# Copies of the rotated queries and keys split by need and shared between VectorE and ScalarE, with other PSUM banks for the raw scores

## The chip, the cores and the metric

The kernel runs on all eight cores of one Trainium2 chip. Each core computes half of the tokens of one of four sequences: core 2n takes the even tokens of sequence n, core 2n+1 the odd ones. The cores don't talk to each other. The metric is the device time in microseconds (us) of the slowest core. Below, PE is TensorE, DVE is VectorE, ACT is ScalarE, POOL is GpSimd and SP is SyncE.

## The reference, cut to what matters

The input has 4 sequences of 750 tokens with 64 channels. Three layers follow: a convolution over 16 tokens (735 tokens are left), a layer of linear attention with a decay, and a block with causal softmax attention and eight experts. The change lies in the softmax attention:

```
h = rmsnorm(x, ln1_w)
q = (h @ wq.T)  -> 4 heads of 16      k, v = (h @ wk.T), (h @ wv.T) -> 2 heads of 16
q = q * cos + rotate_half(q) * sin    k = k * cos + rotate_half(k) * sin
k, v = repeat(k, 2 heads), repeat(v, 2 heads)
scores = q @ k.T / sqrt(16), causal mask
att = softmax(scores);  y = att @ v;  x = x + y @ wo.T
flat = rmsnorm(x, ln2_w);  probs = softmax(flat @ router_w.T);  the best two of 8 experts
out = x + sum over the two experts of weight * (silu(flat @ w1.T) * (flat @ w3.T)) @ w2.T
```

## The kernel before

One core holds 368 tokens of its own, padded to 384, as three tiles of 128. It also computes the keys of the other parity, because its queries look at all tokens. Everything lies in SBUF. Each engine has its own program, written out by hand and run in order, and semaphores tie the engines together. PSUM has 8 banks of 512 fp32 numbers per partition, named by number in the code.

The softmax attention goes in these steps.

- **Rotation.** `rot` holds rotated queries, own keys and other keys. It is cut into two parts, `rot_hi` and `rot_lo`. Eight matmuls (L949) spread the parts over banks 4 and 5 (queries), 2 (own keys) and 3 (other keys), then `spread_done` fires. In each bank partitions 0 to 63 ("lower half") belong to one set of heads and 64 to 127 ("upper half") to the other: for queries the heads 0 and 2, and 1 and 3; for keys group 0 (heads 0 and 1) and group 1 (heads 2 and 3).
- **Copies to SBUF.** ACT copies the queries to `q_t` in two instructions of 64 partitions x 768 (L422), the lower half and then the upper half, and counts `q_ready`. DVE copies the keys to `k_t`, two of 64x768 (L643), group 0 and then group 1, and counts `k_ready`. ACT goes on with `of_expert` (L425), a constant that is needed much later.
- **Raw scores.** To subtract the maximum of each row, PE first computes the raw scores (`raw_scores`, L967, with the mask in L969) in eight pieces, `RAW`, called raw 0 to raw 7 here. Raw 0 to 3 are tile 2 of the queries (the last 128) for the heads 0, 1, 2, 3, with 768 keys each. Raw 4 is tile 1 for heads 0 and 1, 2 x 512. Raw 5 is tile 0 for heads 0 and 1, raw 6 tile 0 for heads 2 and 3, each 2 x 256. Raw 7 is tile 1 for heads 2 and 3. `RAW_BANK` says in which bank a piece begins; 768 and 1024 numbers take two banks. A piece waits until the last piece in its bank was read.
- **Maxima.** DVE reduces each piece in turn (`reduce_raw`, L654) and counts `raw_read`, called reduce 0 to 7 here. POOL cuts the maxima in two bf16 parts, PE turns them into rows in bank 3 (`max_row`, L983), and ACT copies the rows into `q_t` (L431, `max_rows_ready`), so that the next matmul subtracts the maximum. `GROUPS` orders this: row group 0 (tile 2, heads 0 and 1) needs two reduces, row group 1 (tile 2, heads 2 and 3) four.
- **Scores.** `score(0)` to `score(7)` (L995, L998) compute the scores transposed into the banks of `SCORE_BANK`, two banks each. ACT takes the exponential of each (L466, `probs`), and `times_v` (L1012) multiplies with the values. `score(n)` waits for its rows, and for its banks: until the exponential of the last score there is taken, or, where there was none, until the last raw piece there is read.

The part of PE's program that sets the order is: raw 0, raw 1, raw 2, raw 3, raw 4, `max_row(0)`, raw 5, `score(0)`, `max_row(1)`, raw 6, raw 7, `score(1)`, `score(2)`, `max_row(2)`, `score(3)`, `times_v(0)`, and so on. Four matmuls on zeros (L776) stand ahead of raw 0 to keep PE busy.

Of the kernel before, what the change touches and what calls it, by code (L numbers as in the profile page):

```python
# [18 lines left out]
W = 128 * TILES  # L19
# [13 lines left out]
STACK = 4 * HD  # L33
# [32 lines left out]
def audio_tower(nc, x_own, x_other, conv_c, norm_c, attn_c, out_c, w13, w2, out):  # L66
    f32, f32r, bf16 = mybir.dt.float32, mybir.dt.float32r, mybir.dt.bfloat16
    ALU, ACT, AX = mybir.AluOpType, mybir.ActivationFunctionType, mybir.AxisListType

    with ExitStack() as ctx:  # L70
        def sb(name, shape, dt=f32):
            return ctx.enter_context(nc.sbuf_tensor(name, shape, dt))

        def sem(name):
            return ctx.enter_context(nc.semaphore(name))
# [53 lines left out]
        q_t = sb("q_t", [128, NH, W], f32r)  # L129
        k_t = sb("k_t", [128, NKV, TILES, 2, 128], f32r)  # L130
# [30 lines left out]
        def bank(n, m=None):  # L161
            return psum[:, n, :] if m is None else psum[:, n:m, :]
# [22 lines left out]
        cent2_ready, sq2_ready, var2_done, ln2_done, rsn_ready, rsx_ready, xn2_ready, x2_ready = (  # L185
            sem(n) for n in ("cent2_ready", "sq2_ready", "var2_done", "ln2_done", "rsn_ready", "rsx_ready",
                             "xn2_ready", "x2_ready"))
        proj_done, v_done, rope_step, rot_ready, hi_ready, lo_ready, spread_made, spread_done, q_ready, k_ready, v_ready = (
            sem(n) for n in ("proj_done", "v_done", "rope_step", "rot_ready", "hi_ready", "lo_ready", "spread_made",
                             "spread_done", "q_ready", "k_ready", "v_ready"))  # L190

        raw_done, raw_read, max_step, max_parts_ready, max_t_done, max_rows_ready, last_rows_ready = (
            sem(n) for n in ("raw_done", "raw_read", "max_step", "max_parts_ready", "max_t_done", "max_rows_ready",
# [18 lines left out]
        SIDES = (OWN, OTHER)  # L212
# [15 lines left out]
        LATE = [(m, s, 256, 128) for m in range(TILES) for s in range(2)]  # L228
        PARTS = [LATE[:3], LATE[3:]] + [[(0, s, 0, 256), (1, s, 128, 128)] for s in range(2)]
        SCORE = [(0, 0), (0, 1), (1, 0), (1, 1), (2, 0), (3, 0), (2, 1), (3, 1)]  # L230
        SCORE_BANK = (6, 6, 4, 6, 4, 6, 4, 6)
        RAW_BANK = (0, 2, 4, 6, 0, 2, 4, 0)

        def raw_banks(n):
            i, heads = RAW[n]
            return range(RAW_BANK[n], RAW_BANK[n] + 1 + (len(heads) * 256 * (i + 1) > 512))

# [113 lines left out]
        def _(act):  # L351
# [66 lines left out]
            act.wait_ge(mean_done, 1)  # L418
            nc.scalar.activation(mean_rows[0:1], bank(7)[0:1, 0:W], ACT.Copy).then_inc(mean_ready, 1)
            act.wait_ge(spread_done, 1)  # L420
            for n in range(2):
                nc.scalar.activation(q_t[0:STACK].rearrange("p (a b) t -> p b a t", b=2)[:, n], bank(4, 6)[SIDES[n], :, 0:W],  # L422
                                     ACT.Copy).then_inc(q_ready, 1)
            act.wait_ge(out_in, 16)
            nc.scalar.activation(of_expert[:], part["of_expert"][OWN], ACT.Copy).then_inc(of_expert_made, 1)  # L425

# [34 lines left out]
            for n, (some, g) in enumerate(SCORE):  # L461
                if n == 1:
                    max_rows(1)
                act.wait_ge(score_done, n + 1)
                first = SCORE_BANK[n]
                nc.scalar.activation(probs[:, some, g], bank(first, first + 2).rearrange("p a t -> p (a t)")[:, 0:768],  # L466
# [46 lines left out]
        def _(v):  # L513
# [126 lines left out]

            v.wait_ge(spread_done, 1)
            for n in range(2):
                nc.vector.tensor_copy(k_t[0:STACK, n].rearrange("p m s t -> p s m t"),  # L643
                                      bank(2, 4)[SIDES[n], :, 0:W].rearrange("p s (m t) -> p s m t", t=128))\
                  .then_inc(k_ready, 1)


            def reduce_raw(n):
                i, heads = RAW[n]
                w = 256 * (i + 1)  # L650
                first = RAW_BANK[n]
                src = bank(first, first + 2).rearrange("p a t -> p (a t)")[:, 0:w * len(heads)]
# [116 lines left out]
        def _(pe):  # L769
# [182 lines left out]
            def raw_scores(n):  # L952

                i, heads = RAW[n]
                w = 256 * (i + 1)
                before = [k for k in range(n) if RAW_BANK[n] in raw_banks(k)]
                if before:

                    pe.wait_ge(raw_read, before[-1] + 1)
                for k, hh in enumerate(heads):  # L960
                    for c0 in range(0, w, 512):
                        cw = min(512, w - c0)
                        at = w * k + c0
                        place = bank(RAW_BANK[n] + at // 512)[:, at % 512:at % 512 + cw]
                        keys = k_t[:, hh // (NH // NKV)].rearrange("p m s t -> p (m s t)")[:, c0:c0 + cw]
                        diag = c0 + cw == w
                        nc.tensor.matmul(place, q_t[:, hh, 128 * i:128 * i + 128], keys, start=True, stop=not diag)  # L967
                        if diag:
                            last = nc.tensor.matmul(place[:, cw - 256:cw], eye_b[:], neg_q[:], start=False, stop=True)  # L969
                last.then_inc(raw_done, 1)  # L970

            def max_row(k):

                tiles, g, _ = GROUPS[k]
                pe.wait_ge(max_parts_ready, k + 1)
                if 1 <= k <= 2:
                    pe.wait_ge(max_rows_ready, k)
                elif k == 3:
                    pe.wait_ge(last_rows_ready, 1)
                for of_two in range(2):  # L980
                    for n, i in enumerate(tiles):
                        at = 128 * (len(tiles) * of_two + n)
                        last = nc.tensor.matmul(bank(ROW_BANK)[STACK:ROWS, at:at + 128],  # L983
                                                max_parts[:, i, 2 * g + of_two, :], eye_b[:], start=True, stop=True)
                last.then_inc(max_t_done, 1)

            def scores(n):
# [3 lines left out]
                for m, s, t0, w in PARTS[some]:  # L991
                    place = bank(SCORE_BANK[n] + at // 512)[:, at % 512:at % 512 + 2 * w]\
                        .rearrange("p (h t) -> p h t", h=2)
# [10 lines left out]
            def times_v(some, which=slice(None)):  # L1004

                pe.wait_ge(probs_ready, SCORE.index((some, NKV - 1)) + 1)
                starts = np.cumsum([0] + [2 * w for _, _, _, w in PARTS[some]]).tolist()
                for at, (m, s, t0, w) in list(zip(starts, PARTS[some]))[which]:
                    used = min(w, USED - t0)
                    for hh in range(NH):  # L1010
                        g, of_two = hh // 2, hh % 2
                        last = nc.tensor.matmul(bank(2 - some // 2)[HG * hh:HG * hh + HG, t0:t0 + used], v_aug[:, s, m, g, :],  # L1012
                                                probs[:, some, g, at + w * of_two:at + w * of_two + used],
                                                start=some % 2 == 0 and at == 0,
                                                stop=some % 2 == 1 and (m, s, t0, w) == PARTS[some][-1])
                return last
# [7 lines left out]
            def score(n):  # L1024
# [3 lines left out]
                if n in (4, 6):  # L1028
                    pe.wait_ge(last_rows_ready, n // 2 - 1)
                held = [k for k in range(n) if SCORE_BANK[k] == SCORE_BANK[n]]  # L1030
                if held:
                    pe.wait_ge(probs_ready, held[-1] + 1)
                else:
                    raws = [k for k in range(len(RAW)) if set(raw_banks(k)) & {SCORE_BANK[n], SCORE_BANK[n] + 1}]
                    pe.wait_ge(raw_read, raws[-1] + 1)
                scores(n)

            pe.wait_ge(x2_ready, 1)
            pe.wait_ge(q_ready, 1)
            pe.wait_ge(k_ready, 1)  # L1040
            raw_scores(0)
            pe.wait_ge(q_ready, 2)
            pe.wait_ge(k_ready, 2)
            for n in range(1, 5):
                raw_scores(n)
            max_row(0)
            raw_scores(5)
            score(0)
# [277 lines left out]
```

## Time and profile before

| | us |
|---|---|
| median of 3 runs | 76.67 (76.36 to 77.47) |
| the profiled execution | 76.83 |
| span of its slowest core (core 6) | 75.0 |
| PE busy | 64.9 (87%) |
| DVE busy | 41.7 (56%) |
| ACT busy | 37.0 (49%) |
| POOL busy | 14.2 (19%) |
| chain that ended last: PE | 60% of the span |
| chain: DVE | 13% |
| chain: DMA | 12% |
| chain: ACT | 5% |

All numbers of the trace are from core 6, in us from the start of its span. Busy shares are averages over stages that have different limits, so they don't say what a change in one stage is worth. The chain of work that ended last does: it is followed back from the last instruction, at each step to what released it. The rotation ends and the copies begin at 33.8 us, and `times_v(2)` begins at 48.7 us; the change lies between.

### The profile page before, as it was taken

The page shows a single profiled execution, that of the slowest core. Times are in us where ns is not written, and L with a number is a line of the kernel's source. Part 1 is how long each engine was busy: PE and PEld are TensorE (multiplying, and loading weights), DVE is VectorE, ACT ScalarE, POOL GpSimd, SP SyncE. Part 2 cuts the span into 40 slices and gives each one's busy share as a digit, 9 for nine tenths or more (in the row PEclk, how much of TensorE's full clock was granted, in tenths as well). Part 3 has the DMA queues.
Part 4 walks back from the last instruction along what each step waited for, and adds up shares of the span by engine and source line. Part 5 has one row for each costly group of instructions (what it writes and reads, how often), then busy time and mean ns, then how long its engine had stood idle before and what let it go on. Part 6 is the DMA issues. An engine that isn't in the chain of part 4 may idle for free.

```text
span 75.0 us, 1357 instructions; the slowest of 8 cores (73.9 to 75.0 us)
## 1 busy us (share of the span) xinstructions
PE 64.9 (87%) x510; PEld 41.2 (55%) x512; DVE 41.7 (56%) x116; ACT 37.0 (49%) x86; POOL 14.2 (19%) x31
## 2 busy tenths in 40 slices
PE   3992799999999999998889999997799699999900
PEld 1322375657788775953646777664446277364400
DVE  4494743903843204689999942134438965957420
ACT  3307001253533239559525566648565889864020
POOL 6960000070000000000022210000500006669000
PEclk9999758999999999999999999999999999999995
DMA  0979999999300000000000000000000000000002
GB/s 0 218 128 255 297 323 313 303 285 349 141 0 0 0 0 9 0 4 4 0 0 0 0 0 9 0 0 0 0 0 0 0 9 0 0 0 0 0 0 50
DMA packets 1670, 5.06 MB, mean 67 GB/s; under 512 B 320, under 2 KB 896, under 8 KB 1664
## 3 DMA queue, kind: packets, MB, share of 16 engines
q1 hardware_dynamic: 1520, 4.78, 22.3%
q10 hardware_dynamic: 144, 0.20, 0.9%
q8 instruction: 4, 0.07, 0.3%
q14 instruction: 2, 0.02, 0.1%
HBM read 4.88 MB, written 0.09 MB: 66 GB/s over the span
## 4 chain that ended last, share of the span: by engine, by line
PE 60%; DVE 13%; DMA 12%; ACT 5%; SPq 3%; issue 2%; DVEq 0%; ACTq 0%
DMA norm_t<-in_norm_c 12%; PE psum L1127 7%; PE psum L1159 5%; DVE neg_max L654 5%; PE psum L995 4%; PE psum L1012 4%; PE psum L789 3%; PE psum L1149 3%; DVE k_t L643 3%; PE psum L832 2%; PE psum L823 2%; PE psum L930 2%; PE psum L814 2%; SPq L299 2%; PE psum L998 2%
## 5 line engine op out<-in xcount | busy, mean ns | idle before, releaser
L789 PE MATMUL psum<-x_own_in,w_conv 128*64 128x192 f32 x32 | 7.9, 400 | 2.2 <-DVE w_conv L552 2.1
L1127 PE MATMUL psum<-flat,w_t 64*128 64x368 f32 x44 | 8.8, 492 | 0.0
L466 ACT ACTIVATE probs<-psum 128x768 f32<-128x768 f32 x8 | 6.2, 809 | 3.8 <-PE psum L995 2.0
L789 PE MATMUL psum<-x_other_in,w_conv 128*64 128x192 f32 x32 | 8.0, 401 | 0.0
L789 PEld LDWEIGHTS psum<-x_own_in,w_conv 128*64 128x64 f32 x32 | 4.7, 164 | 5.3 <-issue 2.7
L348 POOL TENSOR_TENSOR hid<-hid,route 128x368 f32<-128x368 f32 x6 | 5.8, 965 | 9.4 <-ACT route L494 9.3
L712 DVE TENSOR_TENSOR hid<-psum,silu 128x368 f32<-128x368 f32 x11 | 5.8, 538 | 2.7 <-ACT silu L506 2.5
L654 DVE TENSOR_REDUCE neg_max<-psum 128x1 f32<-128x768 f32 (+2 forms) x8 | 7.1, 953 | 0.1
L776 PE MATMUL psum<-idle 128*128 128x512 bf16 x14 | 5.5, 548 | 1.4 <-DVE idle L514 1.2
L336 POOL CAST max_parts<-neg_max 128x2 bf16<-128x2 f32 (+1 forms) x4 | 0.8, 191 | 25.2 <-DVE neg_max L654 25.2
L995 PE MATMUL psum<-q_t,k_t 128*128 128x256 f32 (+1 forms) x20 | 5.1, 361 | 0.3 <-DVE neg_max L654 0.3
L506 ACT ACTIVATE silu<-psum 128x368 f32<-128x368 f32 x11 | 5.0, 478 | 0.5 <-PE psum L1127 0.5
L1149 PE MATMUL psum<-weights_t,of_expert 64*128 64x368 f32 x11 | 5.3, 506 | 0.0
L967 PE MATMUL psum<-k_t,q_t 128*128 128x512 f32 (+1 forms) x16 | 4.8, 400 | 0.5 <-DVE k_t L643 0.5
L1127 PEld LDWEIGHTS psum<-flat,w_t 64*128 64x128 f32 x44 | 4.6, 185 | 1.0 <-issue 0.2
L789 PEld LDWEIGHTS psum<-x_other_in,w_conv 128*64 128x64 f32 x32 | 4.7, 164 | 0.0
L1159 PE MATMUL psum<-hid,w_t 128*64 128x368 f32 (+1 forms) x24 | 4.2, 460 | 0.0
L494 ACT ACTIVATE route<-psum 128x368 f32<-128x368 f32 x8 | 3.8, 472 | 0.7 <-PE psum L1149 0.7
L776 PEld LDWEIGHTS psum<-idle 128*128 128x128 bf16 x16 | 1.8, 126 | 4.0 <-issue 2.6
L995 PEld LDWEIGHTS psum<-q_t,k_t 128*128 128x128 f32 x20 | 3.4, 194 | 0.9 <-issue 0.7
L967 PEld LDWEIGHTS psum<-k_t,q_t 128*128 128x128 f32 x16 | 2.8, 195 | 1.3 <-issue 0.6
L969 PE MATMUL psum<-neg_q,eye_b 128*128 128x256 bf16 x12 | 3.3, 283 | 0.0
(165 smaller groups left out, 123.4 us busy)
## 6 DMA issues: line engine op xcount, KB each, us to landing
attn_t<-in_attn_c SPq DMA_DIRECT2D x1, 993.0 KB, 11.2
norm_t<-in_norm_c SPq DMA_DIRECT2D x1, 966.0 KB, 9.2
out_t<-in_out_c SPq DMA_DIRECT2D x1, 840.0 KB, 13.4
w_t<-in_w SPq DMA_DIRECT2D x1, 704.0 KB, 14.5
w_t<-in_w SPq DMA_DIRECT2D x1, 352.0 KB, 14.9
conv_t<-in_conv_c SPq DMA_DIRECT2D x2, 128.0 KB, 4.2
conv_t<-in_conv_c SPq DMA_DIRECT2D x1, 256.0 KB, 6.1
x_own_in<-in_x_own ACTq DMA_DIRECT2D x1, 196.0 KB, 2.9
```

The source lines that it names most:

```text
L348: nc.gpsimd.tensor_tensor(hid[:, m], hid[:, m], route[:, m], ALU.mult).then_inc(weighted_pool, 1)
L466: nc.scalar.activation(probs[:, some, g], bank(first, first + 2).rearrange("p a t -> p (a t)")[:, 0:768], ACT.Exp).then_inc(probs_ready, 1)
L506: nc.scalar.activation(silu[:, m % 3], bank(gate_bank(m))[:, 0:USED], ACT.Silu).then_inc(silu_ready, 1)
L654: nc.vector.tensor_reduce(neg_max[:, i, heads[0]:heads[-1] + 1], src.rearrange("p (h t) -> p h t", t=w), AX.X, ALU.max, negate=True).then_ ...
L712: nc.vector.tensor_tensor(hid[:, m], bank(up_bank(m))[:, 0:USED], silu[:, m % 3], ALU.mult)\
L776: nc.tensor.matmul(bank(n), idle[:, 0:128], idle[:], start=True, stop=True)
L789: last = nc.tensor.matmul(bank(n)[SIDES[s], 0:HALF], w_conv[:, j, :], x_in[s][:, HALF * n + j:HALF * n + j + HALF], start=(j == 0), stop=( ...
L967: nc.tensor.matmul(place, q_t[:, hh, 128 * i:128 * i + 128], keys, start=True, stop=not diag)
L995: last = nc.tensor.matmul(place, k_t[:, g, m, s, :], q_t[:, 2 * g:2 * g + 2, t0:t0 + w], start=True, stop=not diag)
L1127: last = nc.tensor.matmul(bank(place)[:, 0:USED], w13_t[SIDES[k], 128 * m:128 * m + 128], flat[SIDES[k], 0:USED], start=True, stop=True)
L1149: nc.tensor.matmul(bank(WEIGHT_BANK[m])[:, 0:USED], of_expert[:, 128 * m:128 * m + 128], weights_t[:], start=True, stop=True).then_inc(spr ...
L1159: done = nc.tensor.matmul(bank(1)[side, some], w2_t[:, m, :], hid[:, m, some], start=(m == 1), stop=last)
```

## The change

ACT's two copies of queries become four, and it also takes the other keys. First come the queries of tile 2 of the lower half (2 heads x 128), then the other keys of group 0 (384), then the same two for the upper half, and last the queries of tiles 0 and 1 (2 heads x 256) for each half. DVE copies only the own keys, 384 per group. Four counts take the place of two: `q_late_ready`, `q_ready`, `k_own_ready`, `k_other_ready`. PE waits for them in three steps. `RAW_BANK` and `SCORE_BANK` change. What PE, DVE and POOL compute, and its order, stays.

```diff
-        SCORE_BANK = (6, 6, 4, 6, 4, 6, 4, 6)
-        RAW_BANK = (0, 2, 4, 6, 0, 2, 4, 0)
+        SCORE_BANK = (6, 6, 0, 6, 4, 6, 4, 6)
+        RAW_BANK = (0, 6, 4, 0, 4, 2, 0, 4)
...
             act.wait_ge(spread_done, 1)
+
+            def take_queries(n, some, ready):
+                nc.scalar.activation(q_t[0:STACK].rearrange("p (a b) t -> p b a t", b=2)[:, n, :, some],
+                                     bank(4, 6)[SIDES[n], :, some], ACT.Copy).then_inc(ready, 1)
+
+            def take_other_keys(g):
+                nc.scalar.activation(k_t[0:STACK, g, :, 1, :], bank(3)[SIDES[g], 0:W].rearrange("p (m t) -> p m t", t=128),
+                                     ACT.Copy).then_inc(k_other_ready, 1)
+
+            late, early = slice(256, W), slice(0, 256)
             for n in range(2):
-                nc.scalar.activation(q_t[0:STACK].rearrange("p (a b) t -> p b a t", b=2)[:, n], bank(4, 6)[SIDES[n], :, 0:W],
-                                     ACT.Copy).then_inc(q_ready, 1)
+                take_queries(n, late, q_late_ready)
+                take_other_keys(n)
+            for n in range(2):
+                take_queries(n, early, q_ready)
...
             v.wait_ge(spread_done, 1)
             for n in range(2):
-                nc.vector.tensor_copy(k_t[0:STACK, n].rearrange("p m s t -> p s m t"),
-                                      bank(2, 4)[SIDES[n], :, 0:W].rearrange("p s (m t) -> p s m t", t=128))\
-                  .then_inc(k_ready, 1)
+                nc.vector.tensor_copy(k_t[0:STACK, n, :, 0, :], bank(2)[SIDES[n], 0:W].rearrange("p (m t) -> p m t", t=128))\
+                  .then_inc(k_own_ready, 1)
...
             pe.wait_ge(x2_ready, 1)
-            pe.wait_ge(q_ready, 1)
-            pe.wait_ge(k_ready, 1)
+            pe.wait_ge(q_late_ready, 1)
+            pe.wait_ge(k_own_ready, 1)
+            pe.wait_ge(k_other_ready, 1)
             raw_scores(0)
+            pe.wait_ge(q_late_ready, 2)
+            raw_scores(1)
+            pe.wait_ge(k_own_ready, 2)
+            pe.wait_ge(k_other_ready, 2)
             pe.wait_ge(q_ready, 2)
-            pe.wait_ge(k_ready, 2)
-            for n in range(1, 5):
-                raw_scores(n)
+            raw_scores(2)
+            raw_scores(3)
+            raw_scores(4)
             max_row(0)
             raw_scores(5)
             score(0)
```

ACT's program from the rotation's end to the first exponential, before (`mean_rows` is a row of means, L431 the copy of a row group):

```order
L419 ACTIVATE mean_rows<-psum 1x384 [waits mean_done,pool_made]
L422 ACTIVATE q_t<-psum 64x2x384 [waits spread_done]
L422 ACTIVATE q_t<-psum 64x2x384
L425 ACTIVATE of_expert<-out_t 64x1408 [waits out_in]
L431 ACTIVATE q_t<-psum 2x2x128 [waits max_t_done]
L466 ACTIVATE probs<-psum 128x768 [waits score_done]
```

And of the changed kernel:

```order
L419 ACTIVATE mean_rows<-psum 1x384 [waits mean_done,pool_made]
L423 ACTIVATE q_t<-psum 64x2x128 [waits spread_done]
L427 ACTIVATE k_t<-psum 64x3x128
L423 ACTIVATE q_t<-psum 64x2x128
L427 ACTIVATE k_t<-psum 64x3x128
L423 ACTIVATE q_t<-psum 64x2x256 x2
L437 ACTIVATE of_expert<-out_t 64x1408 [waits out_in]
L443 ACTIVATE q_t<-psum 2x2x128 [waits max_t_done]
L478 ACTIVATE probs<-psum 128x768 [waits score_done]
```

Two copies became six, in the order of the sum below, all of them ahead of `of_expert` and of the first row group.

PE's program from raw 2 to `max_row(0)`, before (512, 256 and the mask are one piece of 768; raw 4 is 512, mask, 512, mask; the last two rows are `max_row(0)`):

```order
L967 MATMUL psum<-k_t,q_t 128x512
L967 MATMUL psum<-k_t,q_t 128x256
L969 MATMUL psum<-neg_q,eye_b 128x256
L967 MATMUL psum<-k_t,q_t 128x512
L967 MATMUL psum<-k_t,q_t 128x256
L969 MATMUL psum<-neg_q,eye_b 128x256
L967 MATMUL psum<-k_t,q_t 128x512 [waits raw_read]
L969 MATMUL psum<-neg_q,eye_b 128x256
L967 MATMUL psum<-k_t,q_t 128x512
L969 MATMUL psum<-neg_q,eye_b 128x256
L983 MATMUL psum<-eye_b,max_parts 2x128 [waits max_parts_ready]
L983 MATMUL psum<-eye_b,max_parts 2x128
```

And of the changed kernel:

```order
L978 MATMUL psum<-k_t,q_t 128x512 [waits q_ready,k_other_ready,k_own_ready]
L978 MATMUL psum<-k_t,q_t 128x256
L980 MATMUL psum<-neg_q,eye_b 128x256
L978 MATMUL psum<-k_t,q_t 128x512 [waits raw_read]
L978 MATMUL psum<-k_t,q_t 128x256
L980 MATMUL psum<-neg_q,eye_b 128x256
L978 MATMUL psum<-k_t,q_t 128x512 [waits raw_read]
L980 MATMUL psum<-neg_q,eye_b 128x256
L978 MATMUL psum<-k_t,q_t 128x512
L980 MATMUL psum<-neg_q,eye_b 128x256
L994 MATMUL psum<-eye_b,max_parts 2x128 [waits max_parts_ready]
L994 MATMUL psum<-eye_b,max_parts 2x128
```

The matmuls stand in the same order. Raw 2 now waits for the last copy of queries. Raw 3 waits for the reduce of raw 0. The wait of raw 4, which had asked for one reduce (raw 0, in bank 0), asks for three (raw 2, in bank 4). What the orders don't show is a count: `score(0)`, whose banks 6 and 7 held raw 3 before and hold raw 1 now, asks for two reduces in place of four. Of the later ones, raw 6 asks for four reduces (three before), raw 7 for five, as before, `score(2)` for seven, as before, and `score(4)`, which had waited for an exponential, for all eight.

## Rows read from the trace of the kernel before

**Rows 1.** Cores: span from first to last instruction, mean granted clock of PE.

```profile
core 1: 73.9 us, clock 0.994
...
core 6: 75.0 us, clock 0.966
```

**Rows 2.** Chain that ended last, in order: start us, us, engine, tile, line.

```profile
34.82 0.96 DVE k_t L643
...
35.81 3.56 DVE neg_max L654 x4
```

**Rows 3.** Windows of core 6, PE alone: us, PE busy (x instructions), granted clock, DMA share, GB/s.

```profile
39.50:47.70 8.20, 8.19 (x95) 1.00 0.01 2
```

**Rows 4.** ACT's timeline: start us, us, engine, line, operation, out<-in, shapes.

```profile
33.00 0.48 ACT L419 ACTIVATE mean_rows<-psum 1x384 f32<-1x384 f32 x1
33.84 0.81 ACT L422 ACTIVATE q_t<-psum 64x768 fp32r<-64x768 f32 x1 [0.36 <-PE psum L949]
34.67 0.81 ACT L422 ACTIVATE q_t<-psum 64x768 fp32r<-64x768 f32 x1
35.39 1.36 ACT L425 ACTIVATE of_expert<-out_t 64x1408 fp32r<-64x1408 f32 x1
38.55 0.38 ACT L431 ACTIVATE q_t<-psum 2x256 fp32r<-2x256 f32 x1 [1.80 <-PE psum L983]
40.14 0.81 ACT L466 ACTIVATE probs<-psum 128x768 f32<-128x768 f32 x1 [1.22 <-PE psum L995]
40.98 0.38 ACT L431 ACTIVATE q_t<-psum 2x256 fp32r<-2x256 f32 x1
```

**Rows 5.** DVE's timeline, same columns; the x2 row begins with reduce 1.

```profile
33.20 0.54 DVE L638 TENSOR_TENSOR x<-psum,rsx 64x384 f32<-64x384 f32 x1
33.84 0.95 DVE L643 CAST k_t<-psum 64x768 fp32r<-64x768 f32 x1
35.81 0.96 DVE L654 TENSOR_REDUCE neg_max<-psum 128x1 f32<-128x768 f32 x1
36.69 1.81 DVE L654 TENSOR_REDUCE neg_max<-psum 128x1 f32<-128x768 f32 x2
39.28 1.22 DVE L654 TENSOR_REDUCE neg_max<-psum 128x2 f32<-128x1024 f32 x1
```

**Rows 6.** PE's timeline, same columns, from the matmuls on zeros to score(1).

```profile
33.94 0.81 PE L776 MATMUL psum<-idle 128*128 128x512 bf16 x3 [0.16 <-issue]
34.94 0.58 PE L967 MATMUL psum<-k_t,q_t 128*128 128x512 f32 x2 [0.18 <-DVE k_t L643]
35.37 0.28 PE L969 MATMUL psum<-neg_q,eye_b 128*128 128x256 bf16 x1
36.40 0.60 PE L967 MATMUL psum<-k_t,q_t 128*128 128x512 f32 x2
36.87 0.59 PE L967 MATMUL psum<-k_t,q_t 128*128 128x512 f32 x2
38.24 0.27 PE L983 MATMUL psum<-eye_b,max_parts 128*2 128x128 bf16 x2
39.51 0.59 PE L995 MATMUL psum<-q_t,k_t 128*128 128x256 f32 x3 [0.32 <-DVE neg_max L654]
40.04 0.27 PE L983 MATMUL psum<-eye_b,max_parts 128*2 128x128 bf16 x2
40.75 0.48 PE L967 MATMUL psum<-k_t,q_t 128*128 128x512 f32 x1
41.47 0.83 PE L995 MATMUL psum<-q_t,k_t 128*128 128x256 f32 x5
```

**Rows 7.** Windows of core 6, all engines: PE, PEld, DVE, ACT, POOL busy, clock, DMA, GB/s.

```profile
6.00:7.00 1.00, 0.00 (x0) 0.01 (x1) 0.78 (x3) 1.00 (x1) 0.00 (x0) 1.00 1.14 237
...
9.00:10.00 1.00, 1.00 (x10) 0.60 (x8) 0.93 (x5) 0.00 (x0) 0.00 (x0) 0.50 0.90 279
...
52.00:54.00 2.00, 1.23 (x9) 0.87 (x10) 1.25 (x5) 1.19 (x6) 0.61 (x1) 1.00 0.00 0
```

More of the change, by code:

```diff
@@ L187, in audio_tower @@
                              "xn2_ready", "x2_ready"))
-        proj_done, v_done, rope_step, rot_ready, hi_ready, lo_ready, spread_made, spread_done, q_ready, k_ready, v_ready = (
+        proj_done, v_done, rope_step, rot_ready, hi_ready, lo_ready, spread_made, spread_done, q_late_ready, q_ready, k_own_ready, k_other_ready, v_ready = (
             sem(n) for n in ("proj_done", "v_done", "rope_step", "rot_ready", "hi_ready", "lo_ready", "spread_made",
-                             "spread_done", "q_ready", "k_ready", "v_ready"))
+                             "spread_done", "q_late_ready", "q_ready", "k_own_ready", "k_other_ready", "v_ready"))
         raw_done, raw_read, max_step, max_parts_ready, max_t_done, max_rows_ready, last_rows_ready = (
```

## The prediction

> **What bounds the kernel now.** I read the cores first. Core 6 ends last, 1.1 us behind core 1, at a mean clock of 0.966 [rows 1]; the steps below have nearly the same lengths on both. Then I read the chain of work that ended last. Between the rotation and the scores it goes over DVE: the second key copy until 35.78, then four reduces from 35.81, 3.56 us to the start of the next reduce [rows 2]. DVE's timeline shows them back to back: reduce 0 starts at 35.81, reduce 1 at 36.69, reduce 4 at 39.28, so one of 768 takes 0.87 from start to start and 0.95 until its result is there [rows 5]. PE starts `score(0)` at 39.51 and had waited for DVE [rows 6]. The program says which wait it is: banks 6 and 7 held raw 3, so four reduces must be over. Reduce 3 ends at 39.37, 0.14 ahead.
>
> From 39.5 to 47.7 PE is busy 8.19 of 8.20 us at full clock [rows 3]. So what moves the start of `score(0)` should move all that is behind it, unless something there has slack. The question is: when does `score(0)` start in the changed kernel?
>
> **The copies.** ACT's copy of 384 takes 0.48 and that of 768 takes 0.81 [rows 4]. That is 0.33 for 384 numbers more, thus 0.11 for 128: 0.37 for 256 and 0.59 for 512. Neither size has a row of its own at 64 partitions; the two rows bound them from both sides. How the copies follow one another matters too. The second query copy starts at 34.67, 0.02 after the first ended at 34.65, while `of_expert` starts at 35.39, 0.09 before the second copy's end at 35.48 [rows 4]. The pair without overlap is the one in which the input moves from the lower half of PSUM's partitions to the upper. DVE shows it also: the second key copy starts at 34.82 [rows 2], after the first ended at 34.79 [rows 5]. I take an overlap of 0.09 where the half stays and a gap of 0.02 where it changes. That gives on ACT:
>
> late queries, lower: 33.84 to 34.21; other keys, group 0: 34.12 to 34.60; late queries, upper: 34.62 to 34.99; other keys, group 1: 34.90 to 35.38; early queries, lower: 35.40 to 35.99; early, upper: 36.01 to 36.60; `of_expert`: 36.51 to 37.87.
>
> So ACT's last query copy ends at 36.60 instead of 35.48. `of_expert` moves by 1.1 and costs nothing: behind it on ACT is the first row copy, at 38.55 before [rows 4] and later in the sum; if that cover were gone, its 1.36 would count.
>
> The Trainium skill, "ScalarE: Activation LUTs", section "What ACT_TABLE_LOAD costs", says that ACTIVATEs back to back overlap by about 93 ns, whatever they read. The row at 34.67 speaks against it for this pair; by the rule the six copies would end at 36.26, and the time is that of the first rival.
>
> DVE's two own-key copies have 384 each. A DVE instruction on 64x384 takes 0.54 [rows 5], so they end at about 34.96, 0.8 earlier than before. DVE then only waits for raw 0.
>
> **Raw 0 and raw 1.** Raw 0 needs the other keys of group 0, at 34.60. From the end of a copy or reduce to PE's first matmul it takes 0.15 and 0.14 (34.79 to 34.94, 39.37 to 39.51) [rows 5, 6]. The matmuls on zeros end at 34.75 [rows 6]. Both give 34.76. A raw piece of 768 ends 0.71 after its start (34.94 to 35.65) and lets the next start after 0.47 (36.40 to 36.87) [rows 6]. Raw 0 ends at 35.47. With 0.04 from PE to the reader (38.51 to 38.55) [rows 4, 6] reduce 0 starts at 35.51, **0.30 earlier than before**. Raw 1 (late queries of the upper half, 34.99) starts at 35.23, is over at 35.94, and reduce 1 follows at 36.38.
>
> **Raw 2, the step that gives it back.** It needs all queries: 36.60 plus 0.15 is 36.75, where it started at 36.40 before. It ends at 37.46, reduce 2 starts at 37.50 and ends at 38.46. DVE could have taken it at 37.25 (35.51 and two times 0.87), and waits 0.25 for it. Against 37.55 before, nearly all of the lead is gone. The copies on DVE that went away are paid by those that came to ACT.
>
> **Raw 4, the new wait.** It lies in bank 4 behind raw 2 and can't start before reduce 2 has ended: 38.46 plus 0.14 is 38.60. Before it started after raw 3, at 37.35, since raw 0, in its bank, had been read long before. Behind it in PE's queue stand `max_row(0)`, raw 5 and `score(0)`. The maxima for `max_row(0)` are there at about 38 (reduce 1 ends at 37.33, and before it took 0.61 from that end, 37.63, to the matmul at 38.24 [rows 5, 6]), but PE gets to it only when raw 4 is through. Raw 7, of the same size, holds PE for 0.72 (40.75 to 41.47) [rows 6]. So `max_row(0)` starts at 39.32 instead of 38.24. Then 0.27 of matmul [rows 6], 0.04, ACT's copy of 0.38 [rows 4], and 0.11 from that copy to the score (41.36 to 41.47) [rows 4, 6]: `score(0)` at 40.12. The other way to it, `max_row(0)` and raw 5 on PE, takes 0.71 (40.04 to 40.75, the same sizes) [rows 6] and would allow 40.03. That two reduces would do for bank 6 is worth nothing, as they ended at 37.33.
>
> **The sum.** 40.12 less 39.51 is 0.61 later. The same by parts: minus 0.30 for reduce 0, plus 0.25 for DVE's wait for raw 2, and plus 0.66 for the way from reduce 2 over raw 4 and the rows (0.14, 0.72, 0.27, 0.04, 0.38 and 0.11, together 1.66) where it was one more reduce of 0.87 and 0.14, about 1.0.
>
> Is it passed on? ACT takes the first exponential 0.04 after `score(0)`, copies the second row group behind it (40.98 to 41.36), and `score(1)` starts 0.11 later [rows 4, 6]. That way has no slack, so `score(1)` moves by 0.61 too. The other changed waits are covered. Raw 7 needs reduce 4: raw 4 ends about 0.96 after its start, at 39.56 (its last matmuls as in the piece of raw 7), reduce 4 of 1.22 [rows 5] at 40.82, and raw 7 comes at 41.2. `score(4)` needs reduce 7, some 0.5 later than its 42.97 before, but it stands more than a microsecond behind that in PE's queue. Moved to bank 0, `score(2)` waits for the same seven reduces.
>
> The profiled execution took 76.83, so 77.4. Against the median of 76.67 it is **77.3**. The bounds: if ACT's copies all overlap, 0.35 later; if none does (each 0.02 apart), they end 0.36 later than I have, at 36.96, and it is 0.97 later. The forecast's own range is 77.0 to 77.7. I count as faster or slower what is more than 2% (1.5 us) away, about what a measurement of this kernel can tell from no change.
>
> **First rival: ACT is not what binds.** If the last query copy ends by 36.3, as with full overlap, reduce 2 starts right behind reduce 1, at 37.25, the rest of the sum stays, and `score(0)` starts at 39.87: 0.35 later, 77.0. For it speaks that most neighbours on ACT do overlap; against it stand the pairs on ACT and DVE [rows 2, 4, 5].
>
> **Second rival, on the other side: the lead of reduce 0 survives.** If PE's stretch behind raw 4 is not as tight as its busy share says, because busy matmuls are only waiting, the later row group is absorbed by the queue behind it, and the 0.30 that DVE gained remains: 76.4. It decides where `score(1)` starts: at 41.2 in place of 41.47. For it: DVE hands over all the reduces of tile 2 no later than before. Against it: for `score(0)` itself to be earlier, reduce 2 would have to end 1.66 ahead of 39.51, at 37.85, so reduce 0 to start at 35.16, when raw 0 has hardly begun.
>
> **Third rival: the clock.** PE now pauses 0.8 us between raw 1 and raw 2 and 0.7 between raw 3 and raw 4. On core 6 the granted clock was 0.50 between 9 and 10 us after PE had no matmul at all from 6 to 7; between 52 and 54 PE was busy 1.23 of 2.00 us at 1.00 [rows 7]. The pauses here resemble the second case. Should the clock be at 1.2 GHz for even 2 us behind them, a us or more is lost: 78.4 and above.
>
> **How the numbers follow.** Forecast 0.62, first rival 0.17, second 0.12, third 0.05, something else 0.04. The time is that of the forecast, 77.3. The range goes from 76.5, which takes in the first rival and a part of the second, to 77.9, which takes in the upper bound of the copies with the spread of the runs. Faster by 2% would need 75.1, which no case gives: 0.03. Slower by 2% needs 78.2, the third rival: 0.05. The rest, 0.92, is within.
>
> **What would show it.** Reduce 0 about 0.3 earlier after the rotation's end than the 2.0 of before. ACT's copies as a string of 2.76 us with gaps where the half changes. DVE idle about 0.25 ahead of reduce 2 and about as long ahead of reduce 4. PE waiting for DVE ahead of raw 4. `score(0)` 6.3 us after the copies begin, where it was 5.67. It would be wrong if `max_row(0)` came less than 5.2 us after they begin, if ACT's copies took far less or more than 0.37, 0.48 and 0.59, or if PE's busy 8.2 us after `score(0)` turned out to be shorter.

## The result, and the profile after

The changed kernel takes 77.23 us (median of 20 runs), the kernel before 76.45 (20 runs). The ratio is 1.0086, with a 95% interval from 1.0061 to 1.0112: slower by 0.66 us (0.0086 times 76.45), less than 2%. This ratio, like those below, leaves out the few runs that fell in a slower state (here three of the 20 of the changed kernel, at 77.75 and above), so it is not the quotient of the medians, which lie 0.78 apart. The profiled execution has a span of 75.6 us on its slowest core, again core 6, where it was 75.0.

The page of the changed kernel, busy time of each engine:

```profile
PE 64.8 (86%) x510; PEld 41.6 (55%) x512; DVE 40.6 (54%) x116; ACT 38.1 (50%) x90; POOL 14.2 (19%) x31
```

DVE has 1.1 us less work, and ACT has 1.1 more. Neither tells what the change costs. All the times below are from core 6 of one profiled execution each. Executions begin at different times, so I also give them relative to the first copy after the rotation; that is 33.84 us in the kernel before and 33.75 in the changed one. Counted so, the eight cores of a trace lie within 0.05 of each other at `score(0)`, `score(1)` and the last instruction of DVE, so differences of some tenths are clear there.

ACT's timeline of the changed kernel (start us, us, engine, line, operation, out<-in, shapes), answering to [rows 4]:

```profile
33.75 0.38 ACT L423 ACTIVATE q_t<-psum 64x256 fp32r<-64x256 f32 x1 [0.36 <-PE psum L960]
34.03 0.47 ACT L427 ACTIVATE k_t<-psum 64x384 fp32r<-64x384 f32 x1
34.52 0.38 ACT L423 ACTIVATE q_t<-psum 64x256 fp32r<-64x256 f32 x1
34.81 0.48 ACT L427 ACTIVATE k_t<-psum 64x384 fp32r<-64x384 f32 x1
35.31 1.21 ACT L423 ACTIVATE q_t<-psum 64x512 fp32r<-64x512 f32 x2
...
39.63 0.38 ACT L443 ACTIVATE q_t<-psum 2x256 fp32r<-2x256 f32 x1 [1.85 <-PE psum L994]
40.72 0.81 ACT L478 ACTIVATE probs<-psum 128x768 f32<-128x768 f32 x1 [0.71 <-PE psum L1006]
```

The six copies end at 36.52, that is 2.77 after they began. Within a half of the partitions the next one starts early (34.03 is 0.10 ahead of 34.13), and where the half changes it doesn't (34.50 to 34.52).

DVE's timeline, answering to [rows 5]:

```profile
33.75 1.14 DVE L655 CAST k_t<-psum 64x384 fp32r<-64x384 f32 x2
35.39 1.82 DVE L665 TENSOR_REDUCE neg_max<-psum 128x1 f32<-128x768 f32 x2 [0.50 <-PE psum L980]
37.40 1.82 DVE L665 TENSOR_REDUCE neg_max<-psum 128x1 f32<-128x768 f32 x2 [0.19 <-PE psum L980]
39.43 1.82 DVE L665 TENSOR_REDUCE neg_max<-psum 128x2 f32<-128x1024 f32 x2 [0.21 <-PE psum L980]
```

Reduce 0 starts at 1.64 in place of 1.97. Then DVE idles ahead of reduce 2 (0.19) and ahead of reduce 4 (0.21). In the kernel before it ran its eight reduces without such a wait:

```profile
35.81 7.16 DVE L654 TENSOR_REDUCE neg_max<-psum 128x1 f32<-128x768 f32 x8
```

PE's timeline, answering to [rows 6]:

```profile
34.64 0.59 PE L978 MATMUL psum<-k_t,q_t 128*128 128x512 f32 x2
36.66 0.58 PE L978 MATMUL psum<-k_t,q_t 128*128 128x512 f32 x2 [0.83 <-ACT q_t L423]
38.41 0.49 PE L978 MATMUL psum<-k_t,q_t 128*128 128x512 f32 x1 [0.57 <-DVE neg_max L665]
39.11 0.28 PE L980 MATMUL psum<-neg_q,eye_b 128*128 128x256 bf16 x1
39.33 0.27 PE L994 MATMUL psum<-eye_b,max_parts 128*2 128x128 bf16 x2
40.06 0.62 PE L1006 MATMUL psum<-q_t,k_t 128*128 128x256 f32 x3
```

These are raw 0, raw 2 (which waited 0.83 for ACT's copy), raw 4 (which waited 0.57 for reduce 2) with its last mask, `max_row(0)` and `score(0)`. `score(0)` starts at 6.31, where it was 5.67. From there nothing is made up. Windows (us, PE busy, PEld, DVE, ACT, POOL busy, granted clock, DMA, GB/s) around the two pauses, and of the 8.2 us behind `score(0)`; PEld is PE's loading of weights:

```profile
35.40:36.70 1.30, 0.47 (x4) 0.17 (x2) 1.30 (x2) 1.27 (x3) 0.00 (x0) 1.00 0.00 0
37.80:38.40 0.60, 0.04 (x1) 0.00 (x0) 0.60 (x2) 0.00 (x0) 0.00 (x0) 1.00 0.00 0
40.10:48.30 8.20, 8.20 (x97) 5.88 (x95) 4.73 (x7) 5.02 (x8) 0.81 (x4) 1.00 0.01 2
```

PE is as busy in the third as in [rows 3], 0.6 us later, and the clock stayed full through both pauses. The chain of the changed kernel (start us, us, what), with the steps between the copies and `score(0)` that matter here, and its last row:

```profile
35.92 0.60 ACT q_t L423
36.52 0.14 issue
36.66 0.58 PE psum L978 x2
37.24 0.14 PE psum L980
37.38 0.02 issue
37.40 0.97 DVE neg_max L665
38.37 0.04 issue
38.41 0.49 PE psum L978
...
39.39 0.20 PE psum L994 x2
...
40.28 0.40 PE psum L1006 x3
...
72.56 0.53 DVE out_sb L777
```

Against [rows 2], ACT's last copy has taken the place of DVE's, and one reduce with raw 4 behind it has taken the place of four reduces. The last instruction of DVE starts 38.81 after the copies begin (72.56 less 33.75). I use that number for every kernel, since it leaves out what comes ahead of the change. In the kernel before it was 38.14 (71.98 less 33.84):

```profile
71.98 0.53 DVE out_sb L766
```

So the traces say 0.67 later, and the ratio of the runs says 0.66.

### The profile page after: what moved, and what is told of

It reads as the page before. It is cut to its first block, busy times and chain, and to the rows that moved or that the text cites. A ratio compares the mean times of both kernels' runs of the same rounds, so it can differ in the third digit from the quotient of the medians.

```text
span 75.6 us, 1361 instructions; the slowest of 8 cores (74.4 to 75.6 us)
## 1 busy us (share of the span) xinstructions
PE 64.8 (86%) x510; PEld 41.6 (55%) x512; DVE 40.6 (54%) x116; ACT 38.1 (50%) x90; POOL 14.2 (19%) x31
## 4 chain that ended last, share of the span: by engine, by line
PE 68%; DVE 8%; ACT 8%; DMA 8%; issue 2%; SPq 2%; DVEq 0%; ACTq 0%
PE psum L800 8%; DMA conv_t<-in_conv_c 8%; PE psum L1143 7%; PE psum L1175 5%; PE psum L1006 4%; PE psum L1023 4%; PE psum L978 3%; PE psum L1165 3%; ACT q_t L423 3%; PE psum L843 2%; PE psum L834 2%; PE psum L941 2%; PE psum L825 2%; PE psum L1009 2%; PE psum L855 2%
## 5 line engine op out<-in xcount | busy, mean ns | idle before, releaser
L361 ACT ACTIVATE h<-psum 128x192 f32<-128x192 f32 x2 | 0.7, 330 | 5.3 <-PE psum L800 5.3
```

## The experiments

The change has two parts, copies and banks, and the raw pieces can be laid in other banks than in either kernel. The first four runs take these apart.

**The banks alone.** The kernel before with the two new rows of banks:

```diff
-        SCORE_BANK = (6, 6, 4, 6, 4, 6, 4, 6)
-        RAW_BANK = (0, 2, 4, 6, 0, 2, 4, 0)
+        SCORE_BANK = (6, 6, 0, 6, 4, 6, 4, 6)
+        RAW_BANK = (0, 6, 4, 0, 4, 2, 0, 4)
```

> The banks of the change with the old four copies. Theory (the new wait of raw 4 for reduce 2, with max_row(0) and score(0) queued behind it, sets the loss): reduce 0 starts 1.97 us after the copies begin, reduce 2 ends at 4.66, and from raw 4 to score(0) it takes the 1.65 that the trace of the changed kernel shows, so score(0) comes at about 6.35 where it was at 5.67, and the kernel is 0.6 to 0.7 us slower: ratio 1.008 to 1.009, as slow as the whole change. Rival (the later last query copy on ACT is the loss): the copies are the old ones, so nothing is lost, ratio 1.000.

Measured: ratio 1.0108 (1.0064 to 1.0153). PE's timeline of this run, raw 4, its last mask, `max_row(0)` and `score(0)`; the copies begin at 32.61:

```profile
37.32 0.51 PE L967 MATMUL psum<-k_t,q_t 128*128 128x512 f32 x1 [0.96 <-DVE neg_max L654]
...
38.03 0.28 PE L969 MATMUL psum<-neg_q,eye_b 128*128 128x256 bf16 x1
38.24 0.27 PE L983 MATMUL psum<-eye_b,max_parts 128*2 128x128 bf16 x2
...
38.98 0.62 PE L995 MATMUL psum<-q_t,k_t 128*128 128x256 f32 x3
```

Raw 4 waits 0.96 for reduce 2, and `score(0)` starts at 6.37. The last instruction starts at 38.84, so with the old copies the loss is all there (0.70), and it isn't the later copy on ACT. Of PE's waits up to `score(0)`, that of raw 4 is the one that the kernel before doesn't have; what it costs is taken apart further down.

**The copies alone**, with the old banks:

```diff
-        SCORE_BANK = (6, 6, 0, 6, 4, 6, 4, 6)
-        RAW_BANK = (0, 6, 4, 0, 4, 2, 0, 4)
+        SCORE_BANK = (6, 6, 4, 6, 4, 6, 4, 6)
+        RAW_BANK = (0, 2, 4, 6, 0, 2, 4, 0)
...
             pe.wait_ge(q_late_ready, 2)
-            raw_scores(1)
             pe.wait_ge(k_own_ready, 2)
             pe.wait_ge(k_other_ready, 2)
+            raw_scores(1)
             pe.wait_ge(q_ready, 2)
```

> The six copies of the change with the old banks (raw 1 in bank 2 then waits for the other keys of group 1, raw 2 in bank 4 for all queries). Theory: reduce 0 at 1.64 after the copies begin, reduce 2 held until 3.65 by the last query copy, reduce 3 ends at 5.47, score(0) at 5.61 against 5.67: 0.06 earlier, ratio 0.999. Rival (the copies on ACT are the loss, or the pause they make in PE's work costs clock): score(0) 0.3 or more later, ratio 1.004 to 1.009.

Measured: ratio 1.0015 (0.9978 to 1.0053), no difference that can be measured. In the trace `score(0)` starts at 5.57 (38.75 less 33.18) and the last instruction at 38.02 (71.20 less 33.18), 0.12 earlier than before:

```profile
36.00 0.62 PE L978 MATMUL psum<-k_t,q_t 128*128 128x512 f32 x2 [0.44 <-ACT q_t L423]
...
38.75 0.47 PE L1006 MATMUL psum<-q_t,k_t 128*128 128x256 f32 x2
```

The first row is raw 2, which waits for the last query copy here too. So of the 0.33 that reduce 0 wins, 0.12 is left.

**The third banks.** Raw 2 needs only late queries, but in both kernels it lies in bank 4, which holds the query copies' input until the last of them is done. Here it goes to bank 6, and the piece that waits for the bank is raw 3. Raw 4 is back behind raw 0:

```diff
-        SCORE_BANK = (6, 6, 0, 6, 4, 6, 4, 6)
-        RAW_BANK = (0, 6, 4, 0, 4, 2, 0, 4)
+        SCORE_BANK = (6, 6, 4, 6, 4, 6, 4, 6)
+        RAW_BANK = (0, 2, 6, 4, 0, 2, 4, 0)
...
             pe.wait_ge(q_late_ready, 2)
-            raw_scores(1)
             pe.wait_ge(k_own_ready, 2)
             pe.wait_ge(k_other_ready, 2)
+            raw_scores(1)
+            raw_scores(2)
             pe.wait_ge(q_ready, 2)
-            raw_scores(2)
```

> The six copies with a third choice of banks: raw 0 to 7 in 0, 2, 6, 4, 0, 2, 4, 0 and the scores as in the kernel before. Raw 2 then needs only late queries, raw 4 only reduce 0, and score(0) three reduces. Theory: no reduce waits for a copy any more (DVE back to back from 1.64), max_row(0) at 4.3 and score(0) at about 5.0 after the copies begin where it was 5.67; then max_row(1) binds, which needs reduce 3 (ends at 5.19, and 0.61 more): 5.80 against 6.20. The gain that is passed on is 0.35 to 0.40 us: ratio 0.995. Rival (a start of score(0) is passed on in full): 0.65 us, ratio 0.991. Rival (nothing but PE's busy stretch counts): 1.000.

Measured: ratio 0.9964 (0.9929 to 0.9998), and again beside the changed kernel:

> The third banks with six copies again. Its trace had score(1) at 7.21 in place of 7.63, so 0.42 us less: ratio 0.9945, and no less than 0.993. Rival (the gain was the chip's scatter): 1.000.

> The changed kernel itself, beside the next two on one chip. Both theories: ratio 1.007 to 1.011.

Measured on that chip: 0.994 (0.990 to 0.998) for the third banks, and 1.0111 (1.0055 to 1.0167) for the change. This version beats both kernels, by well under 2%; the first interval only just leaves out 1.000, the second does so clearly. Its timeline on PE (`score(0)`, then `max_row(1)`) and on DVE, with the copies from 32.51:

```profile
37.45 0.63 PE L1006 MATMUL psum<-q_t,k_t 128*128 128x256 f32 x3
38.28 0.27 PE L994 MATMUL psum<-eye_b,max_parts 128*2 128x128 bf16 x2 [0.20 <-POOL max_parts L338]
```

```profile
34.15 5.87 DVE L665 TENSOR_REDUCE neg_max<-psum 128x1 f32<-128x768 f32 x7 [0.50 <-PE psum L980]
```

`score(0)` starts at 4.94, 0.73 earlier than before. But then PE waits for POOL, which waits for reduce 3, and `score(1)` starts at 7.21 against 7.63: 0.42 is left. The last instruction starts at 37.70 (70.21 less 32.51), 0.44 earlier. DVE's reduces run without a gap again, so the 0.33 of reduce 0 reaches reduce 3 undiminished, and the second row group with it.

**The third banks with the old copies.** The kernel before with `RAW_BANK = (0, 2, 6, 4, 0, 2, 4, 0)` and nothing else:

> The third banks with the old four copies. Theory: score(0) starts at about 5.13 after the copies begin instead of 5.67, but max_row(1) still needs reduce 3, which has not moved (6.14 against 6.20), so only 0.06 us is gained, ratio 0.999: the banks alone are worth nothing and the copies alone are worth nothing, and only both together pay. Rival (score(0) is passed on in full): 0.5 us, ratio 0.993.

Measured: ratio 1.0000 (0.9967 to 1.0034). PE's timeline, `score(0)` and `max_row(1)`, copies from 32.99:

```profile
38.12 0.62 PE L995 MATMUL psum<-q_t,k_t 128*128 128x256 f32 x3
39.10 0.27 PE L983 MATMUL psum<-eye_b,max_parts 128*2 128x128 bf16 x2 [0.35 <-POOL max_parts L338]
```

`score(0)` starts 0.54 earlier than before (5.13), and almost nothing of it arrives: `max_row(1)` is at 6.11 against 6.20, the last instruction at 38.03 against 38.14. An earlier `score(0)` only runs into the next wait. A later one, in the changed kernel, was passed on in full.

**What is queued behind raw 4.** The changed kernel with one line of PE's program moved:

```diff
             raw_scores(3)
-            raw_scores(4)
             max_row(0)
+            raw_scores(4)
```

> The changed kernel with max_row(0) moved ahead of raw 4 in PE's program, nothing else. Theory (the wait of raw 4 hurts by what is queued behind it): max_row(0) goes at about 4.06 us after the copies begin in place of 5.58, ACT's row copy is over before raw 4 starts at 4.66, and score(0) follows raw 5 at about 5.90 (6.31 in the changed kernel, 5.67 before). Of the loss of 0.66 about 0.4 comes back: ratio to the kernel before 1.003 to 1.004. Rival (the rows don't matter, raw 4 and raw 5 alone are what score(0) waits for): score(0) stays at about 6.2 and the ratio at 1.008.

Measured: 0.999 (0.9934 to 1.0047) on a chip whose runs scattered more. That speaks against 1.008, but holds 1.000 as well as 1.003. So it was timed again:

> The changed kernel with max_row(0) ahead of raw 4, timed again because the first interval (0.993 to 1.005) was too wide. Its trace had score(0) at 5.91 and score(1) at 7.87 after the copies begin (7.63 before, 8.29 in the changed kernel), so 0.24 us slower than before and 0.42 faster than the change: ratio 1.003. Rival (what the trace shows at score(1) is lost or made up further on): 1.000 or 1.008.

Measured: 1.0032 (0.9997 to 1.0067), on the chip where the change itself had 1.0111. The interval leaves out 1.008 and only just holds 1.000. The first trace of this kernel, `max_row(0)`, raw 4 and `score(0)`, copies from 33.00:

```profile
37.05 0.27 PE L994 MATMUL psum<-eye_b,max_parts 128*2 128x128 bf16 x2
37.68 0.51 PE L978 MATMUL psum<-k_t,q_t 128*128 128x512 f32 x1 [0.35 <-DVE neg_max L665]
...
38.91 0.36 PE L1006 MATMUL psum<-q_t,k_t 128*128 128x256 f32 x1
```

`score(0)` starts at 5.91 and the last instruction at 38.37 (71.37 less 33.00): 0.23 later than before, 0.44 earlier than in the changed kernel. Two thirds of the loss were the first row group standing in PE's queue behind a piece that had to wait. The last third was not taken apart; raw 4, which still waits for reduce 2, and raw 5 still stand ahead of `score(0)` there.

**The order of two copies.** The changed kernel with ACT's last two copies swapped:

```diff
-            for n in range(2):
+            for n in (1, 0):
                 take_queries(n, early, q_ready)
```

> The changed kernel with ACT's last two copies swapped: early queries of the upper half first, then of the lower. Theory (two instructions overlap on ACT by 0.09 where their input stays in one half of PSUM's partitions, and don't where the half changes): the copy of the early upper queries now starts about 0.09 before the end of the other keys of group 1, the last one ends at about 2.66 after the copies begin in place of 2.77, and raw 2 and all behind it come 0.11 earlier. Rival (neighbours overlap or not whatever half they read): the string keeps its 2.77.

Measured: ratio 1.0109 (0.999 to 1.0228), which says nothing at this size. ACT's timeline does, copies from 33.64:

```profile
34.70 0.48 ACT L427 ACTIVATE k_t<-psum 64x384 fp32r<-64x384 f32 x1
35.07 1.21 ACT L423 ACTIVATE q_t<-psum 64x512 fp32r<-64x512 f32 x2
```

The early upper queries start at 35.07, 0.11 ahead of the end of the upper keys (35.18). The string ends at 2.64 in place of 2.77, and `score(0)` starts at 6.19 in place of 6.31. Only the neighbours' halves had changed, so it is the change of half that costs the overlap. The swap shortens the kernel a little: the last instruction starts at 38.66 in place of 38.81.

**One wait in place of three.** The changed kernel with the waits for keys moved:

```diff
             pe.wait_ge(q_late_ready, 2)
-            raw_scores(1)
             pe.wait_ge(k_own_ready, 2)
             pe.wait_ge(k_other_ready, 2)
+            raw_scores(1)
             pe.wait_ge(q_ready, 2)
             raw_scores(2)
```

> The changed kernel with the two waits for keys of group 1 moved from raw 2 to raw 1, so that raw 2 has only the wait for the last query copy. Theory (PE starts 0.14 after the awaited work where several semaphores are waited for, and 0.04 where one is, as raw 4 and the runs with the old banks show): raw 2 starts 0.05 after the last query copy in place of 0.14, reduce 2 starts 0.09 earlier, and max_row(0) and score(0) as well. Rival (the 0.14 belongs to a hand-over from ACT): unchanged.

Timed in two runs only (77.88 us beside 77.52), too few for a verdict. PE's timeline, raw 2 and raw 4, copies from 33.28:

```profile
36.10 0.62 PE L978 MATMUL psum<-k_t,q_t 128*128 128x512 f32 x2 [0.43 <-ACT q_t L423]
...
37.89 0.51 PE L978 MATMUL psum<-k_t,q_t 128*128 128x512 f32 x1 [0.57 <-DVE neg_max L665]
```

Raw 2 starts at 2.82 in place of 2.91, 0.05 after the copies' end, as expected. So the 0.14 does not belong to a hand-over from ACT: it goes with the other waits. But raw 2 then takes 0.50 until raw 3 in place of 0.46, and raw 4 starts at 4.61 in place of 4.66: only 0.05 is passed on, about half of what I expected, and `score(0)` is 0.04 earlier. The weight loads of raw 2, in the changed kernel and then in this one, show where the rest is:

```profile
36.63 0.30 PEld L978 LDWEIGHTS psum<-k_t,q_t 128*128 128x128 f32 x2 [0.99 <-issue]
36.10 0.30 PEld L978 LDWEIGHTS psum<-k_t,q_t 128*128 128x128 f32 x2 [0.62 <-ACT q_t L423]
```

In the changed kernel the load runs 0.03 ahead of its matmul (36.63, 36.66), here both start together (36.10). Counted from the copies' start the load comes at 2.82 in place of 2.88, so 0.06 is the gain that can be passed on.

**Is DVE the bound in the third banks?** That kernel with raw 6 ahead of the second row group:

```diff
             score(0)
-            max_row(1)
             raw_scores(6)
+            max_row(1)
```

> The kernel of the third banks and six copies with raw 6 moved ahead of max_row(1) in PE's program. Theory (in that kernel the reduces on DVE are the bound, back to back up to the last): score(1) comes 0.1 earlier (7.1 after the copies begin in place of 7.21), but score(2) needs reduce 6, which can't end before 7.55, so nothing is passed on: the ratio to the kernel before stays at 0.996. Rival (PE's order is still the bound there): another 0.1 to 0.3 us gained, ratio 0.993 to 0.995.

Measured: 0.999 (0.995 to 1.0031), on the chip with more scatter; the interval holds 0.996 and 1.000. The traces are sharper: `score(1)` starts at 7.13 in place of 7.21, and the last instruction at 37.70 (70.94 less 33.24), where the third banks had 37.70. PE wins only that much because raw 7 now waits for reduce 4 (it starts at 6.39, 0.04 after that reduce), and the 0.08 is lost behind `score(1)`, where `score(2)` needs reduce 6: its first mask is at 7.93, against 7.91 in the third banks.

The traces side by side, in us after the copies begin:

```
kernel                        copies  banks    raw 4  score(0)  score(1)  last DVE  to before
before                        old     old      3.51   5.67      7.63      38.14      0.00
the change                    new     changed  4.66   6.31      8.29      38.81     +0.67
banks alone                   old     changed  4.71   6.37      8.35      38.84     +0.70
copies alone                  new     old      3.80   5.57      7.52      38.02     -0.12
third banks                   new     third    3.32   4.94      7.21      37.70     -0.44
third banks, old copies       old     third    3.51   5.13      7.54      38.03     -0.11
the change, rows first        new     changed  4.68   5.91      7.87      38.37     +0.23
```

## Why the prediction came out as it did

The time, 77.3 us, was 0.07 above the measured median; that it is so near is in part luck, as the sum started from 76.67, the median of three runs, where 20 runs give 76.45. The fair comparison is the difference: 0.61 in the sum, 0.67 in the traces. By its steps:

- **What bounds the kernel.** It said that what moves `score(0)` moves all behind it. For a later start this held: 0.64 at `score(0)`, 0.66 at `score(1)`, 0.67 at the end. For an earlier one it doesn't hold, as the third banks with the old copies show (0.54 at `score(0)`, 0.11 at the end). The prediction named the exception of slack but didn't see that the second row group stood right behind as the next bound. The 3.56 that it reads from the chain goes to the end of reduce 3, not to the start of the next reduce (3.47); the sum doesn't use it.
- **The copies.** Forecast 2.76 for the string of six, measured 2.77; forecast 0.37, 0.48 and 0.59 each, measured 0.38, 0.47 to 0.48 and 0.59 to 0.60. The change of half as the place without overlap held and was then tested. The upper bound was summed wrongly: only two of the five hand-overs were taken to overlap, so without any overlap the copies end at 36.82 and not 36.96, 0.22 later than forecast, and the kernel is 0.83 and not 0.97 later. The measured value lies below both.
- **Raw 0 and reduce 0.** Forecast 0.30 earlier, measured 0.33.
- **Raw 2 gives it back.** The 0.25 counts from 37.25, when the next reduce could have started with the spacing of 0.87; measured from the same point it is 0.27 (3.65 less 3.38). The 0.19 that DVE's row shows counts from the end of reduce 1, and from there the forecast had 0.17 (37.50 less 37.33). The prediction says that raw 2 needs all queries; by its data it needs only the late ones, and it is the bank it writes to that makes it wait, as the third banks show. The copies alone confirm that it happens in the old banks too.
- **Raw 4, the new wait.** Three terms were mis-sized and nearly cancel, which is luck. From reduce 2 to raw 4 it took 0.04 (38.37 to 38.41) and not 0.14: raw 4 waits for one semaphore only, while the rows that the term came from had several. Raw 4 held `max_row(0)` for 0.92 (38.41 to 39.33) and not 0.72: the row matmul comes 0.22 after the last mask, where in the piece taken as a model, raw 7, the next matmul came 0.04 after it. And from `max_row(0)` to `score(0)` it took 0.73 (39.33 to 40.06) and not 0.80: ACT's row copy ends at 40.01, 0.05 ahead of the score and not 0.11, and the chain goes over PE's own queue (`max_row(0)`, raw 5), for which the forecast had 0.71. The way from reduce 2's start to `score(0)` was forecast at 2.62 and measured at 2.66. The step as such holds: with old copies and new banks the loss is whole, and with `max_row(0)` ahead of raw 4 two thirds of it are gone. Raw 7 is put at 41.2 in the prediction; by its own sum it comes at 41.36 (40.75 and 0.61), which is 7.52 after the copies begin, and it came at 7.58. The wait stays covered either way.
- **The first rival** (all neighbours on ACT overlap) fell: the handovers from lower to upper and back did not overlap, and the string took 2.77 where full overlap would have given 2.42 (36.26 less 33.84). The Trainium skill, "VectorE: DVE Perf Modes", section "Two Vector instructions with no wait between them", says of Vector that an instruction whose input starts in another group of partitions than the last one read from the same memory waits until all earlier ones have finished. The rows of DVE agree (34.79 to 34.82 before), and the rows of ACT look the same (34.50 to 34.52 in the changed kernel).
- **The second rival** (the lead of reduce 0 survives, 76.4) fell in the changed kernel: nothing behind `score(0)` absorbed its delay. In the third banks the lead does survive (76.08 and 76.03 us, beside 76.47 and 76.46 of the kernel before), but by another way: there no reduce waits for a copy.
- **The third rival** (the clock) fell: 1.00 in both pauses and behind them.

The loss of 0.67 is thus that of the new banks, 0.70, less 0.03 that the new copies give back in them; in the old banks they gave 0.12.

## What to carry to other kernels

When a piece of work gets another buffer, look at which reader must have finished there, and then at everything that stands behind that piece in the engine's queue: here a piece waiting for reduce 2 held back rows that could go 1.5 us earlier (`max_row(0)` at 4.05 in place of 5.58). Splitting copies by need pays only if no early consumer still waits for the last copy, be it only because it is to write into the bank that this copy reads. Two changes that are each worth almost nothing (0.12 and 0.11 us in the traces, no measurable difference in time) can be worth 0.44 together, when each leaves a wait that the other removes; test the pair before dropping either.

## What the runs showed of the hardware that I had not expected

PE started 0.04 to 0.05 us after the awaited work where one semaphore was waited for (raw 4 in the changed kernel, raw 2 in the copies alone), and 0.14 after it where there were several (raw 2 in the changed kernel). Moving two of the waits elsewhere won 0.09 at the first matmul, but 0.06 at its weight load, of which 0.05 reached raw 4. And the small row matmul with two columns of weights started 0.21 to 0.22 after the start of the mask ahead of it in each of these kernels where nothing else held it, although a matmul of fp32 scores in the same place starts after 0.04. It isn't peculiar to the rows: `times_v(1)`, with 32 columns of weights, starts 0.21 after the mask ahead of it (46.46 to 46.67 in the changed kernel). The cause stays open.
